# Attention softmax of three units: its steps dealt out between the rotations, shift and scale on GpSimd

## What was changed

For units 0 to 2 the subtraction of the maximum and the scaling by the inverse sum move from VectorE to GpSimd, between its rotation additions; unit 3 keeps both on VectorE. VectorE's remaining softmax steps are placed between the rotations instead of in one row. On TensorE the scores of unit u-1 come after the second projection of unit u instead of inside the fifth, and the value products of unit u-2 come after the fourth and the fifth. ScalarE's copies and exponentials alternate.

```diff
@@ -229,6 +229,9 @@
         shifted = sem("shifted")
         exp_done = sem("exp_done")
         scores_read = sem("scores_read")
+        max_known = sem("max_known")
+        sum_known = sem("sum_known")
+        scaled = sem("scaled")
         probsT_ready = sem("probsT_ready")
         pv_filled = sem("pv_filled")
         o_copied = sem("o_copied")
@@ -334,6 +337,14 @@
         def o_src(b):
             return ps[:, 4 + b, :].rearrange("p (i j q) -> p i j q", i=2, q=S)
 
+        def rows_of(s):
+            return pr[:, s].rearrange("p (n k) -> p n k", k=S)
+
+        def of_row(m, s):
+            return st[:, s, m, :, None].broadcast_to([P, CT * BT, S])
+
+        LAST = len(units) - 1
+
         def half_tiles(c, half):
             return range(c * CT + half * CT // 2, c * CT + (half + 1) * CT // 2)
 
@@ -414,6 +425,15 @@
 
             pool.wait_ge(mix_gathered[0], 16)
             pool.wait_ge(mix_gathered[1], 16)
+
+            def shift_rows(u, s):
+                pool.wait_ge(max_known, 2 * u + s + 1)
+                nc.gpsimd.tensor_tensor(rows_of(s), rows_of(s), of_row(0, s), ALU.subtract).then_inc(shifted, 1)
+
+            def scale_rows(u, s):
+                pool.wait_ge(sum_known, 2 * u + s + 1)
+                nc.gpsimd.tensor_tensor(rows_of(s), rows_of(s), of_row(2, s), ALU.mult).then_inc(scaled, 1)
+
             for n, job in enumerate(ropes):
                 kind, c, g = job[:3]
                 u = units.index((c, g))
@@ -425,6 +445,14 @@
                 b = rope_s[:, n % 2].rearrange("p e (b s) -> p e b s", s=S)
                 dst = k_sb[:, u % 2] if kind == "k" else q_sb[:, u % 2, :, :, job[3], :]
                 nc.gpsimd.tensor_tensor(dst, a, b, ALU.add).then_inc(rope_done, 1)
+                if kind == "q" and job[3] == 2 and u >= 1:
+                    shift_rows(u - 1, 0)
+                    shift_rows(u - 1, 1)
+                if kind == "q" and job[3] == 3 and u >= 1:
+                    scale_rows(u - 1, 0)
+                if kind == "k" and u >= 2:
+                    scale_rows(u - 2, 1)
+            scale_rows(LAST - 1, 1)
 
 
             for c in range(NC):
@@ -520,13 +548,13 @@
             copy_xT(1)
             mixing_matrices(1)
             copy_v(0)
-            exp(0, 0)
-            exp(0, 1)
-            for u in range(2):
-                copy_o(u, 0)
-                copy_o(u, 1)
-                exp(u + 1, 0)
-                exp(u + 1, 1)
+            for u in range(1, len(units)):
+                if u >= 2:
+                    copy_o(u - 2, 0)
+                exp(u - 1, 0)
+                if u >= 2:
+                    copy_o(u - 2, 1)
+                exp(u - 1, 1)
             copy_v(1)
             exp(3, 0)
             exp(3, 1)
@@ -711,28 +739,25 @@
                 dve.wait_ge(dve_freed, freed_by[job][1])
                 dve.sem_inc(rope_prod, 1)
 
-            def rows_of(s):
-                return pr[:, s].rearrange("p (n k) -> p n k", k=S)
-
-            def softmax_shift(u, s):
+            def turn_scores(u, s):
 
                 if s == 0:
                     dve.wait_ge(scores_filled, u + 1)
                 if u:
                     dve.wait_ge(probsT_ready, 2 * (u - 1) + s + 1)
-                ins = nc.vector.transpose(pr[:, s], ps[:, 4 + s, :])
-                ins.then_inc(scores_read, 1)
+                nc.vector.transpose(pr[:, s], ps[:, 4 + s, :]).then_inc(scores_read, 1)
+
+            def row_max(u, s):
                 dve.wait_ge(scores_read, 2 * u + s + 1)
-                link(nc.vector.tensor_reduce(st[:, s, 0], rows_of(s), AX, ALU.max))
-                nc.vector.tensor_tensor(rows_of(s), rows_of(s), st[:, s, 0, :, None].broadcast_to([P, CT * BT, S]),
-                                        ALU.subtract).then_inc(shifted, 1)
-
-            def softmax_norm(u, s):
+                nc.vector.tensor_reduce(st[:, s, 0], rows_of(s), AX, ALU.max).then_inc(max_known, 1)
+
+            def row_sum(u, s):
                 dve.wait_ge(exp_done, 2 * u + s + 1)
                 link(nc.vector.tensor_reduce(st[:, s, 1], rows_of(s), AX, ALU.add))
-                link(nc.vector.reciprocal(st[:, s, 2], st[:, s, 1]))
-                link(nc.vector.tensor_tensor(rows_of(s), rows_of(s), st[:, s, 2, :, None].broadcast_to([P, CT * BT, S]),
-                                             ALU.mult))
+                nc.vector.reciprocal(st[:, s, 2], st[:, s, 1]).then_inc(sum_known, 1)
+
+            def turn_probs(u, s):
+                dve.wait_ge(scaled, 2 * u + s + 1)
                 if u:
 
                     dve.wait_ge(pv_filled, 2 * u)
@@ -888,23 +913,35 @@
                 rope(job)
             for u in range(1, len(units)):
                 k_job, *q_jobs = qk_jobs(*units[u])
+                rope(k_job)
                 if u >= 2:
-
-                    softmax_norm(u - 2, 0)
-                    softmax_norm(u - 2, 1)
-                rope(k_job)
+                    row_sum(u - 2, 1)
                 rope(q_jobs[0])
+                if u >= 2:
+                    turn_probs(u - 2, 0)
+                    turn_probs(u - 2, 1)
                 rope(q_jobs[1])
+                turn_scores(u - 1, 0)
+                turn_scores(u - 1, 1)
                 rope(q_jobs[2])
-                softmax_shift(u - 1, 0)
+                row_max(u - 1, 0)
+                row_max(u - 1, 1)
                 rope(q_jobs[3])
-                softmax_shift(u - 1, 1)
-            softmax_norm(2, 0)
-            softmax_norm(2, 1)
-            softmax_shift(3, 0)
-            softmax_shift(3, 1)
-            softmax_norm(3, 0)
-            softmax_norm(3, 1)
+                row_sum(u - 1, 0)
+            row_sum(LAST - 1, 1)
+            turn_probs(LAST - 1, 0)
+            turn_probs(LAST - 1, 1)
+            turn_scores(LAST, 0)
+            turn_scores(LAST, 1)
+            for s in range(2):
+                row_max(LAST, s)
+                dve.wait_ge(max_known, 2 * LAST + s + 1)
+                nc.vector.tensor_tensor(rows_of(s), rows_of(s), of_row(0, s), ALU.subtract).then_inc(shifted, 1)
+            for s in range(2):
+                row_sum(LAST, s)
+                dve.wait_ge(sum_known, 2 * LAST + s + 1)
+                nc.vector.tensor_tensor(rows_of(s), rows_of(s), of_row(2, s), ALU.mult).then_inc(scaled, 1)
+                turn_probs(LAST, s)
             residual(0, 0)
             second_norm(0, 0)
             residual(0, 1)
@@ -1081,33 +1118,23 @@
                 for _ in qk_products(job):
                     pass
 
-            def products_and_attend(job, u, n):
-
-
-
-                attending = attend(u, n)
-                for m, _ in enumerate(qk_products(job)):
-                    if m == 3:
-                        for _ in range(4 * BT):
-                            next(attending)
+            def attend_all(u, n):
+                for _ in attend(u, n):
+                    pass
 
             def project_qk(u):
 
                 k_job, *q_jobs = qk_jobs(*units[u])
                 products(k_job)
                 products(q_jobs[0])
+                scores(u - 1)
+                products(q_jobs[1])
+                products(q_jobs[2])
                 if u >= 2:
-                    products_and_attend(q_jobs[1], u - 2, 0)
-                    products_and_attend(q_jobs[2], u - 2, 1)
-                else:
-                    products(q_jobs[1])
-                    products(q_jobs[2])
-                last_job = qk_products(q_jobs[3])
-                next(last_job)
-                next(last_job)
-                scores(u - 1)
-                next(last_job)
-                next(last_job)
+                    attend_all(u - 2, 0)
+                products(q_jobs[3])
+                if u >= 2:
+                    attend_all(u - 2, 1)
 
             def project_v(c):
                 for job in v_jobs(c):
@@ -1126,9 +1153,10 @@
                     pe.wait_ge(xT_copied, 1)
                     pe.wait_ge(mask_ready, 1)
                 if u:
-
-                    pe.wait_ge(o_copied, min(2 * u, 4))
                     pe.wait_ge(scores_read, 2 * u)
+                if u >= 2:
+
+                    pe.wait_ge(o_copied, 2 * (u - 1))
                 for s in range(2):
                     nc.tensor.matmul(ps[:, 4 + s, :].rearrange("p (n t) -> p n t", t=S), ident16,
                                      mask16[:, None, :].broadcast_to([P, CT * BT, S]), start=True, stop=False)
@@ -1152,9 +1180,8 @@
                     pe.wait_ge(*freed_by["v", c, CT // 2 - 1])
                     if u:
                         pe.wait_ge(o_copied, 2 * u)
-                    if u == 2:
-
-                        pe.wait_ge(scores_read, 2 * len(units))
+
+                    pe.wait_ge(scores_read, 2 * min(u + 2, len(units)))
                 else:
                     pe.wait_ge(o_copied, 2 * u + 1)
                 for i in range(2):
```

## The computation

```python
# hidden: the 32 x 32 mixed tokens of each batch, 16 query heads, 4 key heads, head size 128
x = rmsnorm(hidden, ln1_w)
q, k, v = x @ wq, x @ wk, x @ wv              # split into heads
q = q * cos + rotate_half(q) * sin
k = k * cos + rotate_half(k) * sin
scores = einsum('bhqd,bhkd->bhqk', q, k) / sqrt(128)
scores = where(causal, scores, -1e9)
attn = softmax(scores, axis=-1)               # rows of 32 keys
o = einsum('bhqk,bhkd->bhqd', attn, v)
x = resid + o @ wo
# then: rmsnorm, top-4 of 32 experts, shared expert; second layer: mixing, low-rank products
```

## Where the time went without the edit

| | |
|---|---|
| median of 3 runs | 417.65 us (415.63 to 418.67) |
| profiled execution, its own time | 415.05 us |
| its span in the trace | 413.3 us |
| TensorE matmul busy | 375.9 us (91%) |
| VectorE busy | 225.1 us (54%) |
| ScalarE busy | 117.4 us (28%) |
| GpSimd busy | 158.7 us (38%) |
| mean granted TensorE clock | 0.963 |
| the scores of units 0, 1 and 2 end at | 66.89, 97.40 and 128.02 us (so one unit from mark to mark) |

### Its profile

How to read it: one execution, slowest core, us unless ns; L and a number is a source line. 1 busy time by engine, 2 the same in 40 slices (tenths; PEclk the granted TensorE clock), 3 DMA queues, 4 the chain that set the end, 5 groups by cost and what they waited for, 6 DMA issues and landing times.

```text
span 413.3 us, 7393 instructions
## 1 busy us (share of the span) xinstructions
PE 375.9 (91%) x2342; PEld 255.4 (62%) x2345; DVE 225.1 (54%) x592; ACT 117.4 (28%) x335; POOL 158.7 (38%) x142
## 2 busy tenths in 40 slices
PE   8989999499499999999965599999999998889997
PEld 3444445144154788889652378878888875467775
DVE  1467267946946933114589644566644443256752
ACT  0221100022022342202010045555555553023322
POOL 1006445253253000000059575555555530777700
PEclk9999999789799999999988599999999999999999
DMA  5781000000000390650199145565557994234401
GB/s 166 239 337 27 1 0 2 2 0 2 1 2 2 113 293 6 254 205 0 48 294 315 49 136 154 164 145 152 162 159 136 144 136 126 89 102 129 127 28 37
DMA packets 24424, 46.28 MB, mean 112 GB/s; under 512 B 6224, under 2 KB 19024, under 8 KB 22992
## 3 DMA queue, kind: packets, MB, share of 16 engines
q1 hardware_dynamic: 17968, 32.65, 23.6%
q0 software_dynamic: 4704, 12.85, 15.6%
q10 hardware_dynamic: 1728, 0.46, 0.6%
HBM read 35.20 MB, written 10.75 MB: 111 GB/s over the span
## 4 chain that ended last, share of the span: by engine, by line
PE 73%; DVE 13%; DMA 7%; issue 3%; POOL 2%; ACT 1%; SPq 0%; DVEq 0%; POOLq 0%; ACTq 0%
PE ps L1324 14%; PE ps L1186 14%; PE ps L1074 14%; PE ps L1338 7%; PE ps L1305 4%; PE ps L1118 3%; PE ps L1402 3%; PE ps L1440 3%; DMA arena<-wv 2%; PE ps L1166 2%; PE ps L1141 2%; PE ps L1331 2%; POOL arena L456 2%; PE ps L1422 1%; DMA arena<-w_cond,subj 1%
## 5 line engine op out<-in xcount | busy, mean ns | idle before, releaser
L1074 PE MATMUL ps<-xT,arena 128*128 128x512 f32 x160 | 75.2, 622 | 12.5 <-DVE arena L708 11.4
L427 POOL TENSOR_TENSOR arena<-arena 128x1024 f32<-128x1024 f32 x20 | 47.1, 2354 | 82.7 <-DVEq L712 82.7
L445 POOL DMA_INDIRECT arena<-normed_tokens,src_i x64 | 60.5, 945 | 46.8 <-PE ps L1305 40.5
L1324 PE MATMUL ps<-arena 128*128 x256 | 67.7, 387 | 0.0
L1074 PEld LDWEIGHTS ps<-xT,arena 128*128 128x128 f32 x160 | 30.8, 199 | 50.9 <-issue 35.3
L1186 PE MATMUL ps<-arena 128*128 128x256 f32 x256 | 58.6, 384 | 0.0
L1186 PEld LDWEIGHTS ps<-arena 128*128 128x128 f32 x256 | 47.5, 190 | 6.7 <-issue 0.2
L434 POOL TENSOR_SCALAR arena<-iota,lane_f,cst 128x128 f16<-128x128 f16 x20 | 18.3, 926 | 77.1 <-DVE lane_f L819 77.1
L1324 PEld LDWEIGHTS ps<-arena 128*128 128x128 f32 x256 | 43.6, 190 | 5.5
L934 DVE SCALAR_TENSOR_TENSOR arena<-arena,ps 128x128 f32<-128x128 f32 x64 | 18.4, 287 | 50.3 <-ACT arena L576 50.2
L456 POOL DMA_INDIRECT arena<-expert_out,slot_i x32 | 30.8, 963 | 23.5 <-DMA expert_out<-arena 14.1
(11 more groups left out here) (151 smaller groups left out, 459.9 us busy)
## 6 DMA issues: line engine op xcount, KB each, us to landing
expert_out<-arena SPq DMA_DIRECT2D x64, 128.0 KB
arena<-weg SPq DMA_DIRECT2D x2, 2048.0 KB, 10.6
arena<-weu SPq DMA_DIRECT2D x2, 2048.0 KB, 17.2
arena<-wed SPq DMA_DIRECT2D x1, 4096.0 KB, 12.9
arena<-x SPq DMA_DIRECT2D x2, 1024.0 KB, 6.6
arena<-wq SPq DMA_DIRECT2D x1, 2048.0 KB, 9.1
arena<-wo SPq DMA_DIRECT2D x1, 2048.0 KB, 14.7
normed_tokens<-xs SPq DMA_DIRECT2D x2, 512.0 KB, 10.3
```

The lines of the kernel that those rows point to most:

```text
L427: nc.gpsimd.tensor_tensor(dst, a, b, ALU.add).then_inc(rope_done, 1)
L445: pool.indirect_dma_start(out=xg[:, n % XB, :], out_offset=None, in_=xd, in_offset=bass.IndirectOffsetOnAxis(ap=src_i[:, n:n + 1], axis=0) ...
L1074: last = nc.tensor.matmul(slot(job)[:, e, :], w, xT[:, hc, c * CW:(c + 1) * CW], start=(hc == 0), stop=(hc == HC - 1))
L1324: last = nc.tensor.matmul(ps[:, g_bank + k % 2, 0:2 * I], xgT[:, k % 2, hc, :], w, start=(hc == 0), stop=(hc == HC - 1))
```

## Expected

TensorE was taken to bound the kernel, apart from its wait for VectorE; two units saving 2 x 7.7 = 15.4 us, plus 0.3 us of issue idle per unit, gave 16 us and a forecast of 401.7 us, range 398.5 to 407.

## Measured

Change in run time: -3.7%.

The kernel after takes 401.53 us (median of 4 runs, 399.62 to 403.76) against 417.11 us for the kernel before: a ratio of 0.9628, 95% interval 0.9566 to 0.969. It is faster by 15.6 us.

A forecast was written before the change was run, and what follows sets the result against it.

The forecast's parts named there:

- one wait of 5.7 us a unit: In each of two middle attention units TensorE waits 5.7 us for VectorE's softmax steps in a row, freeing slots late.
- the lowered clock: TensorE's clock of 0.89 in the middle units slows matmuls behind the wait, costing another 1.9 us a unit.
- The sum: Two middle units fall from 30.5 to about 22.8 us, 15.4 us, plus issue idle: 16 us in all.
- 0.3 us of issue idle: Idle issue time in each middle attention unit, claimed to go as well: 0.3 us per unit.
- 22.6 us of TensorE's work: TensorE's own time in a middle unit once the clock recovers: 24.5 - 1.9 = 22.6 us.
- a wait of 0.45 us: Small wait left before value products: both score banks are transposed some 0.45 us after the third query's projection.
- 1.2 us a step: Estimated GpSimd time for a moved 512-column step, from 2.35 us for adding 1024 columns; 16.6 us a unit in all.
- The route to a slower kernel: GpSimd far worse on the broadcast operand: 7 us a step, 39.8 us a unit, about 436 us; slower given 0.02.
- four steps of 0.69 us: VectorE steps given to GpSimd in each unit, lowering VectorE from 20.96 to about 17.5 us a unit.
- one collision of 0.7 us: One VectorE step of 0.69 us took 1.42 us beside GpSimd's addition; the move to GpSimd ends this case.
- a slot ring: TensorE's ring of two slots in the attention units, which come free late behind VectorE's row; wait 5.7 us.

## Review

### Why the prediction was right

The main cause of the 15.6 us: TensorE, which sets the pace, no longer waits in the attention stage. Its idle time there fell from 12.1 to 1.3 us, and since it does not idle, its granted clock stayed at 1.00 instead of 0.92 and the same matmuls took 74.0 instead of 78.2 us (3.5 of these 4.2 us are the clock's, by the run told below; the rest goes with the new order and was not taken apart). Together the stage fell from 90.24 to 75.30 us; the rest of the program differs by no more than it does between kernels that leave it alone.

- **What bounds the stage.** The prediction said: TensorE, but for one wait of 5.7 us a unit for VectorE's row of softmax steps. Right: the wait is gone. One of 0.64 us a unit is left, ahead of the value products, and the prediction had foreseen it as 0.45 us.
- **The clock.** It said that the wait costs another 1.9 us a unit through the lowered clock. Shown by itself: the kernel before with TensorE kept at work on zeros during the wait, and nothing else changed, took 0.9924 of its time (0.9885 to 0.9962), and its stage was 3.5 us shorter, 1.75 us a unit. The level fell behind 5.7 us of idle and the eight records behind it took 5.50 us; kept at work, 3.70 us. The Trainium skill, "TensorE: Matmul & The Clock Gate", section "What's actually happening", names two levels, 1.2 and 2.4 GHz; a stage mean of 0.92 is then a mixture of both. The trace agrees so far: the eight records behind the wait took 0.69 us each on average, those ahead of it 0.44 us.
- **The sum, mis-sized by 1 us.** It said that a unit falls from 30.5 to 22.8 us and that 0.3 us of issue idle a unit goes too, 16 us in all. Its own terms, 22.6 us of TensorE's work and a wait of 0.45 us, make 23.05; and the issue idle was already inside the 30.5. Summed rightly they give 2 x 7.5 = 15 us. Measured: 23.06 us a unit, and 14.9 us for the stage. So the forecast of 401.7 us came within 0.2 us of the measured 401.53 in part by luck; rightly added it would have been some 402.7 us.
- **GpSimd's cost.** It estimated 1.2 us a step by its size; the steps took 1.05 us. The route to a slower kernel, by a broadcast operand of 7 us, did not exist.
- **Why GpSimd had to take the steps.** Here the explanation behind the sum was thin. The prediction counted four steps of 0.69 us and one collision of 0.7 us in a unit, as if it were mainly load. With the steps dealt out but all on VectorE the kernel took 409.3 us, and the stage 81.85 us: the new order of the engines alone gives 8.4 of 14.9 us. Most of the other 6.5 us are collisions. Dealt out, three of the four steps of a unit (two in the last) fall beside a GpSimd addition, and they took 2.17, 1.88 and 1.91 us instead of 0.69. In the row of before most of them fell into GpSimd's idle time, so the trace of before showed this only once a unit, as a step of 1.42 us. Load is the smaller part: four more VectorE steps a unit with one SBUF input, in the kernel after, lengthened the stage by 1.25 us; as many of the same 512 columns with two SBUF inputs lengthened it by 12.4 us, and made the kernel 416.5 us, where the kernel before took 419.95 us on the same chip. Steps with one SBUF input that write as many columns, the transpositions, were not held either (two in 1.30 us beside an addition).
- **Why GpSimd alone would not have done.** With the four steps on GpSimd and the row left where it stood, the kernel took 416.4 us against 417.95 for the one before on the same chip: a chain of dependent steps is not shortened by a link that runs elsewhere. And with TensorE's scores and value products, and ScalarE's copies, at their old places in the kernel after, it took 410.4 us: VectorE then holds a rotation for scores that come late (1.75 us in each of three units), and probabilities come late (1.1 us in each of two). With TensorE in its old order and four steps on GpSimd, dealing the rest out shortened the stage from 89.08 to 84.54 us; TensorE's new order gives the last 9.2 us. So every part has a share in the 15 us, and the single effects don't add up. TensorE's new order with VectorE's steps still in a row was not run.

The Trainium skill states this collision as a rule, "SBUF — State Buffer", section "Who interferes with whom": a VectorE instruction with two SBUF inputs contends with a GpSimd instruction that reads SBUF, and the one that comes second blocks; one with at most one SBUF input, outside the two-port modes, does not. The rows here agree. With all steps on VectorE, a two-input step begun at 70.08 us beside an addition ending at 71.70 ended at 72.25; a one-input maximum beside the same addition kept 0.69 us; and in the kernel with four more two-input steps, where VectorE began 0.16 us earlier, GpSimd's two steps took 2.43 instead of 2.05 us. The hold of VectorE is nearly a full one: the blocked step ended 0.55 us behind GpSimd's, little less than the 0.69 us that it takes alone.

### What to carry to other kernels

When a slot ring feeds the pacing engine, ask how many dependent steps of its consumer stand in one row, not how busy the consumer is: here VectorE was 69% busy (61.94 of 90.24 us) and still cost TensorE 14.9 us. When you deal such steps out between the work of two engines, sort them by their inputs first: those with two SBUF operands are better on the engine that would otherwise block them, if it has room (1.05 us on GpSimd here, against 1.4 to 2.9 us on VectorE beside GpSimd's additions), those with one input or with a PSUM input can stay beside it. And price a wait of the matmul engine with the slower matmuls behind it: 1.75 us on top of 5.7 here.

### What the hardware did that I had not expected

- A subtraction or scaling of 512 columns with a broadcast second operand took 1.05 us on GpSimd, less than half of the 2.35 us of an addition of 1024 columns.
- The collision holds whichever engine comes second. VectorE took 2.89 us for a 0.69 us step that began 0.01 us behind a GpSimd addition, nearly three times what a step of that size took on GpSimd (1.05 us). GpSimd, coming second, lost 0.38 us to the 0.52 us of a VectorE step that were left when it began.
- Five microseconds of matmuls on zeros, in a wait of TensorE that they do not shorten, brought the otherwise unchanged kernel to 0.9924 of its time (0.9885 to 0.9962).
